# Last LayerNorms of a two-layer graph and expert model: inverse root split between ScalarE and VectorE instead of GpSimd's power

## The chip, the cores and the metric

The kernel runs on one core of a Trainium2 chip, as one program. The metric is the device time of one execution in microseconds (us), the median of several runs. The engines are named as in the profile: PE is TensorE, DVE VectorE, ACT ScalarE, POOL GpSimd, SP SyncE.

## The reference

The input `x` is 32 graphs of 256 nodes with 128 features. Each of two layers is a graph step and then a mixture of experts:

```python
x = x + _L0_gnn_ref(_layernorm(x), adj, ...)
x = x + _L0_ffn_ref(_layernorm(x), ...)   # 8 experts, top 2, hidden 512, gelu
x = x + _L1_gnn_ref(_layernorm(x), adj, ...)
x = x + _L1_ffn_ref(_layernorm(x), ...)   # 16 experts, top 2, hidden 256, relu
```

The change is in the end of the last of them, which norms the sum once more:

```python
sel = jnp.take_along_axis(expert_out, topk_idx[:, :, :, None], axis=2)
moe = jnp.sum(topk_w[..., None] * sel, axis=2)
y = x + moe
mu = jnp.mean(y, axis=-1, keepdims=True)
var = jnp.var(y, axis=-1, keepdims=True)
return (y - mu) / jnp.sqrt(var + EPS) * gamma + beta
```

## The kernel before, in words

The 8192 tokens are 64 tiles of 128 rows, two tiles to a graph. They lie in SBUF all the time (`xs`, and `kept` for the normed copy). An expert layer is done in chunks of graphs: the first layer's chunks have 20, 20 and 24 tiles, the second's 20, 20, 12 and 12 (`SECOND_CHUNKS`). For one chunk:

- `Route` (DVE) ranks the logits and gives each token two slots.
- `Scatter.pool` (L1098) writes each normed tile to two sets of rows of `x_rows` in HBM, sorted by expert, with one indirect DMA per tile and choice on POOL's queue.
- `Experts` loops over tiles of 128 sorted rows. PE transposes a tile (L984), ACT copies it (L1042), PE makes the hidden layer (L994), ACT applies bias and relu (L1058, two instructions of 128x128), PE projects (L1002), DVE adds the bias (L1079), and SP stores pairs of tiles to `y_rows` (L967). SP also loads each tile's expert weights `e_W` (L1036). The second layer's last chunk has 39 such tiles.
- `LastNorm` takes the second layer's chunk back. `pool_gather` (L1627) gathers for each graph four tiles of `y_rows` with four indirect DMAs on POOL into a ring of four graphs (`l_y`). It waits for all stores of the chunk, and for `moe_done` of the graph four before.

`LastNorm.vector` does this for a graph on DVE: weigh and add the two experts' rows ("first" L1670, "moe" L1675, each for two tiles), `bn_stats` (L1680), `bn_aggr` (L1687), variance plus eps (`l_var_eps`, L1693), and add beta to x (L1699). For a pair of graphs then comes: POOL raises the four columns of `l_var_eps` to the power -0.5 (`pool_powers`, L1638) giving `l_rstd`; DVE makes `l_neg_mean` (L1707); ACT norms four tiles (L1649, "normed"); DVE multiplies by gamma (L1711) and adds (L1716); SP stores `out_x`.

Each engine runs its instructions in order. The order is set before the run: every step is a generator that yields a planned time (a table of start times and strides, `LAST` and `TILES`, plus a `lag` of each step), and `weave` merges all steps of an engine by these times. So LastNorm's instructions of one chunk stand between the expert tiles of the chunks after it. Order on an engine is fixed, and an instruction that waits holds all that stand behind it.

```python
lag = dict(first=1.27, moe=1.48, stats=1.57, meanvar=1.88, var_eps=1.96, x_beta=0.37, powers=2.31, neg_mean=2.38,
           normed=2.54, scaled=2.81, result=2.83, store=3.11)
```

Of the kernel before, what the change touches and what calls it, by code (L numbers as in the profile page):

```python
# [6 lines left out]
ACT = mybir.ActivationFunctionType  # L7
# [1557 lines left out]
class LastNorm:  # L1565

    lag = dict(first=1.27, moe=1.48, stats=1.57, meanvar=1.88, var_eps=1.96, x_beta=0.37, powers=2.31, neg_mean=2.38,
# [3 lines left out]
    def __init__(self, sem, sb, c, w, xs, kept, route, experts, layer, out_dram, B):  # L1573
# [18 lines left out]
        self.rstd_done = sem("l_rstd_done")  # L1592
        self.neg_mean_done = sem("l_neg_mean_done")
# [35 lines left out]

    def pool_powers(self, pool, chunk, clock):  # L1630
        first, graphs = self.graphs(chunk)
        for n in graphs[1::2]:
            pair = n // 2
            yield clock[n - first + self.lag["powers"]]
            pool.wait_ge(self.var_eps_done, n + 1)
            if pair >= 2:
                pool.wait_ge(self.normed_done, pair - 1)
            pool.tensor_tensor(self.rstd[:, pair % 2], self.var_eps[:, pair % 2], self.c.neg_half[:, 0:4], ALU.pow  # L1638
                               ).then_inc(self.rstd_done, 1)

# [12 lines left out]
    def vector(self, dve, chunk, clock, n):  # L1653
        first, lag = chunk.first // 2, self.lag
        pair, second = n // 2, n % 2
# [35 lines left out]
        if pair >= 2:  # L1691
            dve.wait_ge(self.rstd_done, pair - 1)
# [8 lines left out]
        if second:  # L1701
            yield due("neg_mean")
            dve.wait_ge(self.rstd_done, pair + 1)
            if pair >= 2:
                dve.wait_ge(self.normed_done, pair - 1)
            means = self.meanvar[:, n % 4 - 1:n % 4 + 1, :, 0].rearrange("p n t -> p (n t)")
            dve.scalar_tensor_tensor(self.neg_mean[:, pair % 2], means, -1.0, self.rstd[:, pair % 2], ALU.mult,  # L1707
                                     ALU.mult).then_inc(self.neg_mean_done, 1)
# [82 lines left out]
def whole(nc, sem, sb, psum, w, out_dram, scratch, B, T):  # L1791
# [5 lines left out]
    first = RoutedLayer(sem, sb, w, "b_", ["L0_ffn_Wg", "L0_ffn_bg", "L0_ffn_W1", "L0_ffn_b1", "L0_ffn_W2",  # L1797
                                           "L0_ffn_b2"], 0, logits, T, True)
# [12 lines left out]
    plan = Plan(first.chunks, second.chunks)  # L1811
# [26 lines left out]
    with nc.Block() as block:  # L1838
# [34 lines left out]
        def _(pool):  # L1873
# [4 lines left out]
                  *[last.pool_powers(pool, k, plan.last[k.number]) for k in second.chunks],  # L1878
# [24 lines left out]
        def _(act):  # L1903
# [6 lines left out]
                  *[last.scalar(act, k, plan.last[k.number]) for k in second.chunks])  # L1910
# [48 lines left out]
```

## Time and profile before

| | |
|---|---|
| median of 3 runs | 1110.51 us (1109.72 to 1110.85) |
| the profiled execution's own time | 1108.59 us |
| its span in the trace | 1106.0 us |
| busy share of PE, DVE, ACT, POOL | 83%, 63%, 62%, 58% |
| instructions in the trace | 28003 |

The span is what the trace covers, and 2.59 us of the execution lie around it. A difference in the span is compared with the profiled execution, and carried to the median as it is.

### The profile page before, as it was taken

How to read it: one execution, taken by the hardware profiler on the slowest of the kernel's cores; microseconds unless marked ns; L12 is line 12 of the kernel's file. 1: busy time of each engine (PE TensorE's matmuls, PEld its weight loads, DVE VectorE, ACT ScalarE, POOL GpSimd, SP SyncE). 2: the span in 40 equal slices, each digit the busy share in tenths (PEclk: the TensorE clock that was granted, in tenths of full speed). 3: DMA queues.
4: the chain of work that ended last, by engine and by line, in shares of the span. 5: the costliest groups of instructions: out<-in, count | busy, mean ns of one | idle time of the engine just before them, and what ended most of it. 6: DMA issues, size and time to landing. Idle time of an engine off the chain costs nothing.

```text
span 1106.0 us, 28003 instructions
## 1 busy us (share of the span) xinstructions
PE 919.8 (83%) x6619; PEld 828.6 (75%) x6619; DVE 692.5 (63%) x2848; ACT 684.6 (62%) x2093; POOL 647.0 (58%) x670
## 2 busy tenths in 40 slices
PE   6999999998997999878998887988867877877800
PEld 4999788888997999868888786877757766766600
DVE  4888888874321475456578456689678763266654
ACT  2555655556553577777877775777767764666621
POOL 2332248877777571044542766767866677766673
PEclk9999999999998999989999995999999998999955
DMA  6556244537886885344675633766435775878721
GB/s 185 203 206 223 77 123 132 131 98 224 243 246 184 238 250 160 112 136 135 177 202 150 179 122 89 201 178 180 150 111 157 218 231 175 237 202 230 218 76 51
DMA packets 216252, 189.11 MB, mean 171 GB/s; under 512 B 32289, under 2 KB 184865, under 8 KB 215969
## 3 DMA queue, kind: packets, MB, share of 16 engines
q1 hardware_dynamic: 199712, 153.75, 47.8%
q0 software_dynamic: 16384, 33.59, 10.4%
q8 instruction: 62, 1.02, 0.4%
q14 instruction: 94, 0.76, 0.3%
HBM read 130.82 MB, written 56.43 MB: 169 GB/s over the span
## 4 chain that ended last, share of the span: by engine, by line
PE 49%; issue 18%; POOL 14%; DVE 7%; ACT 6%; DMA 1%; SPq 1%; ACTq 1%; DVEq 1%; POOLq 0%
PE bank L1002 17%; PE bank L994 15%; POOL x_rows L1098 6%; PE bank L476 2%; PE bank L417 2%; POOL l_y L1627 2%; PE bank L984 2%; PE bank L1397 2%; POOL a_powers L397 2%; ACT e_hidT L1058 2%; PE bank L440 1%; POOL c_powers L1365 1%; PE bank L1423 1%; PE bank L231 1%; POOL m_y L1140 1%
## 5 line engine op out<-in xcount | busy, mean ns | idle before, releaser
L994 PE MATMUL bank<-e_xT,e_W 128*128 128x128 f32 x1944 | 282.9, 282 | 13.2 <-ACT e_xT L1042 3.2
L994 PEld LDWEIGHTS bank<-e_xT,e_W 128*128 128x128 f32 x1944 | 252.7, 196 | 19.9 <-issue 9.5
L1058 ACT ACTIVATE e_hidT<-bank,b_b 128x128 f32<-128x128 f32 x596 | 170.8, 373 | 108.5 <-PE bank L994 107.4
L1002 PE MATMUL bank<-b_W,e_hidT 128*128 x1192 | 168.6, 285 | 9.9 <-ACT e_hidT L1058 7.3
L1002 PEld LDWEIGHTS bank<-b_W,e_hidT 128*128 128x128 f32 x1192 | 147.4, 194 | 16.7 <-issue 13.0
L1058 ACT ACTIVATE e_hidT<-bank,d_b 128x128 f32<-128x128 f32 x376 | 118.1, 366 | 64.8 <-PE bank L994 62.5
L1098 POOL DMA_INDIRECT x_rows<-kept,d_slot x128 | 127.8, 998 | 48.1 <-issue 35.3
L1002 PE MATMUL bank<-d_W,e_hidT 128*128 x752 | 131.3, 298 | 27.7 <-issue 14.2
L1627 POOL DMA_INDIRECT l_y<-y_rows,d_slot x128 | 126.0, 984 | 37.3 <-issue 36.1
L1098 POOL DMA_INDIRECT x_rows<-kept,b_slot x128 | 124.5, 973 | 37.4 <-issue 37.0
L1079 DVE TENSOR_TENSOR e_y<-bank,b_b 128x128 f32<-128x128 f32 x149 | 43.3, 291 | 163.1 <-PE bank L1002 159.0
L1002 PEld LDWEIGHTS bank<-d_W,e_hidT 128*128 128x128 f32 x752 | 100.4, 193 | 52.5 <-issue 49.9
L1079 DVE TENSOR_TENSOR e_y<-bank,d_b 128x128 f32<-128x128 f32 x188 | 54.3, 289 | 103.0 <-PE bank L1002 94.7
L397 POOL TENSOR_TENSOR a_powers<-a_squares,neg_half 128x6 f32<-128x6 f32 (+2 forms) x36 | 44.6, 1238 | 120.1 <-DVE a_squares L270 78.5
L984 PE MATMUL bank<-ident,e_x 128*128 128x128 f32 x337 | 94.6, 281 | 12.6 <-DMA e_x<-x_rows 6.2
L1365 POOL TENSOR_TENSOR c_powers<-c_squares,neg_half 128x2 f32<-128x2 f32 (+1 forms) x43 | 37.8, 880 | 92.9 <-DVE c_squares L270 69.8
L1140 POOL DMA_INDIRECT kept<-y_rows,b_slot x64 | 62.4, 976 | 27.6 <-issue 16.9
L1042 ACT COPY e_xT<-bank 128x128 f32<-128x128 f32 x188 | 50.1, 267 | 37.6 <-PE bank L984 34.6
L1140 POOL DMA_INDIRECT m_y<-y_rows,b_slot x64 | 63.0, 984 | 17.8 <-issue 17.6
L417 PE MATMUL bank<-a_aggT,a_W1w 128*128 128x256 f32 x256 | 69.0, 394 | 2.4 <-DVE a_b L183 1.1
L476 PE MATMUL bank<-a_W,a_act_hid 128*128 128x128 f32 x512 | 62.5, 275 | 0.4 <-ACT a_act_hid L489 0.4
L984 PEld LDWEIGHTS bank<-ident,e_x 128*128 128x128 f32 x337 | 49.3, 146 | 15.5 <-issue 7.9
(175 smaller groups left out, 1852.9 us busy)
## 6 DMA issues: line engine op xcount, KB each, us to landing
e_W<-in_L_ffn_W SPq DMA_DIRECT2D x149, 256.0 KB
e_W<-in_L_ffn_w SPq DMA_DIRECT2D x188, 128.0 KB
e_x<-x_rows SPq DMA_DIRECT2D x165, 128.0 KB
y_rows<-e_y SPq DMA_DIRECT2D x165, 128.0 KB
x_rows<-kept SPq DMA_DIRECT2D x22, 512.0 KB, 4.5
a_adj<-in_adj SPq DMA_DIRECT2D x32, 256.0 KB, 2.9
c_adj<-in_adj SPq DMA_DIRECT2D x32, 256.0 KB
xs<-in_x SPq DMA_DIRECT2D x32, 128.0 KB
```

Source lines behind the costliest of these rows:

```text
L397: pool.tensor_tensor(self.powers[:, s % 2, own], self.squares[:, s % 2, own], self.c.neg_half[:, own], ALU.pow).then_inc(self.powers_done, 1)
L417: mm = pe.matmul(self.hid_ps[k][:, 256 * (j % 2):256 * (j % 2) + 256], self.c.a_W1w[:, P * j:P * j + P], self.aggT[:, n % 2], start=True, ...
L476: mm = pe.matmul(self.out_ps[:, P * h:P * h + P], self.act_hid[:, n % 2, 256 * j + P * h:256 * j + P * h + P], c.a_W2[:, j], start=(j == 0 ...
L984: pe.transpose(self.tile_ps[n % 2][:, 0:P], self.x[:, self.row(n)], self.c.ident[:]).then_inc(self.x_turned, 1)
L994: mm = pe.matmul(self.hidT_ps[n % 2][:, P * k:P * k + P], self.W1[:, w, P * k:P * k + P], self.xT[:, n % 2], start=True, stop=True)
L1002: mm = pe.matmul(self.tile_ps[n % 2][:, 256:256 + D], self.hidT[:, n % 2, P * k:P * k + P], layer.W2[:, k * D:][:, bass.ds(column, D)], st ...
L1042: copy(self.xT[:, n % 2], self.tile_ps[n % 2][:, 0:P]).then_inc(self.xT_done, 1)
L1058: op = act.activation(self.hidT[:, n % 2, P * k:P * k + P], self.hidT_ps[n % 2][:, P * k:P * k + P], ACT.Gelu if layer.gelu else ACT.Relu, ...
L1079: dve.tensor_tensor(self.y[:, self.row(n)], self.tile_ps[n % 2][:, 256:256 + D], layer.b2[:, bass.ds(column, D)], ALU.add).then_inc(self.y ...
L1098: pool.indirect_dma_start(chunk.x_dram, bass.IndirectOffsetOnAxis(ap=chunk.layer.slot[:, t, k:k + 1], axis=0), self.kept[:, t], None).then ...
L1140: pool.indirect_dma_start(rows, None, chunk.y_dram, bass.IndirectOffsetOnAxis(ap=self.layer.slot[:, 2 * n + t, k:k + 1], axis=0)).then_inc ...
L1627: pool.indirect_dma_start(self.y[:, n % self.RING, m], None, chunk.y_dram, bass.IndirectOffsetOnAxis(ap=self.layer.slot[:, 2 * n + m // 2, ...
```

## The change

For all chunks of the second layer but its first (20, 12 and 12 tiles, 22 graphs, 11 pairs), `pool_powers` is no longer issued. ACT takes the square root of `l_var_eps` at the planned time of the power (`scalar_roots`), and DVE inverts it in place ahead of `l_neg_mean`, and waits for its own reciprocal. The five pairs of the first chunk stay on POOL. `on_pool` is the number of these pairs.

```diff
--- before.py
+++ after.py
@@ -1566,6 +1566,7 @@
 
 
 
+
     lag = dict(first=1.27, moe=1.48, stats=1.57, meanvar=1.88, var_eps=1.96, x_beta=0.37, powers=2.31, neg_mean=2.38,
                normed=2.54, scaled=2.81, result=2.83, store=3.11)
     RING = 4
@@ -1590,6 +1591,9 @@
         self.meanvar_done = sem("l_meanvar_done")
         self.var_eps_done = sem("l_var_eps_done")
         self.rstd_done = sem("l_rstd_done")
+        self.root_done = sem("l_root_done")
+        self.inverted = sem("l_inverted")
+        self.on_pool = layer.chunks[0].T // 4
         self.neg_mean_done = sem("l_neg_mean_done")
         self.normed_done = sem("l_normed_done")
         self.scaled_done = sem("l_scaled_done")
@@ -1627,6 +1631,13 @@
                 pool.indirect_dma_start(self.y[:, n % self.RING, m], None, chunk.y_dram, bass.IndirectOffsetOnAxis(
                     ap=self.layer.slot[:, 2 * n + m // 2, m % 2:m % 2 + 1], axis=0)).then_inc(self.y_in[n % self.RING], 16)
 
+    def wait_read(self, eng, pair):
+
+        if pair < self.on_pool:
+            eng.wait_ge(self.rstd_done, pair + 1)
+        else:
+            eng.wait_ge(self.root_done, pair + 1 - self.on_pool)
+
     def pool_powers(self, pool, chunk, clock):
         first, graphs = self.graphs(chunk)
         for n in graphs[1::2]:
@@ -1637,6 +1648,15 @@
                 pool.wait_ge(self.normed_done, pair - 1)
             pool.tensor_tensor(self.rstd[:, pair % 2], self.var_eps[:, pair % 2], self.c.neg_half[:, 0:4], ALU.pow
                                ).then_inc(self.rstd_done, 1)
+
+    def scalar_roots(self, act, chunk, clock):
+        first, graphs = self.graphs(chunk)
+        for n in graphs[1::2]:
+            pair = n // 2
+            yield clock[n - first + self.lag["powers"]]
+            act.wait_ge(self.var_eps_done, n + 1)
+            act.wait_ge(self.normed_done, pair - 1)
+            act.activation(self.rstd[:, pair % 2], self.var_eps[:, pair % 2], ACT.Sqrt).then_inc(self.root_done, 1)
 
     def scalar(self, act, chunk, clock):
         first, graphs = self.graphs(chunk)
@@ -1689,7 +1709,7 @@
         yield due("var_eps")
         dve.wait_ge(self.meanvar_done, n + 1)
         if pair >= 2:
-            dve.wait_ge(self.rstd_done, pair - 1)
+            self.wait_read(dve, pair - 2)
         dve.tensor_scalar(self.var_eps[:, pair % 2, 2 * second:2 * second + 2], self.meanvar[:, n % 4, :, 1], LN_EPS,
                           None, ALU.add).then_inc(self.var_eps_done, 1)
         yield due("x_beta")
@@ -1700,9 +1720,12 @@
                           ).then_inc(self.x_beta_done, 1)
         if second:
             yield due("neg_mean")
-            dve.wait_ge(self.rstd_done, pair + 1)
+            self.wait_read(dve, pair)
             if pair >= 2:
                 dve.wait_ge(self.normed_done, pair - 1)
+            if pair >= self.on_pool:
+                dve.reciprocal(self.rstd[:, pair % 2], self.rstd[:, pair % 2]).then_inc(self.inverted, 1)
+                dve.wait_ge(self.inverted, pair + 1 - self.on_pool)
             means = self.meanvar[:, n % 4 - 1:n % 4 + 1, :, 0].rearrange("p n t -> p (n t)")
             dve.scalar_tensor_tensor(self.neg_mean[:, pair % 2], means, -1.0, self.rstd[:, pair % 2], ALU.mult,
                                      ALU.mult).then_inc(self.neg_mean_done, 1)
@@ -1875,7 +1898,7 @@
                   *[mlp.pool(pool, plan.mlp, n) for n in range(B)],
                   *[attention.pool_powers(pool, clock, segment) for clock, segment in zip(plan.attention, segments)],
                   *[combine.pool_powers(pool, k, plan.combine[k.number]) for k in first.chunks],
-                  *[last.pool_powers(pool, k, plan.last[k.number]) for k in second.chunks],
+                  last.pool_powers(pool, second.chunks[0], plan.last[second.chunks[0].number]),
                   *[scatter.pool(pool, k, plan.scatter[k.number], k.index) for k in chunks],
                   *[combine.pool_gather(pool, k, plan.gather[k.number]) for k in first.chunks],
                   *[last.pool_gather(pool, k, plan.last[k.number]) for k in second.chunks])
@@ -1907,7 +1930,8 @@
                   *[combine.scalar(act, k, plan.combine[k.number], n) for k in first.chunks for n in k.graphs()],
                   *[route.scalar(act, k, plan.route[k.number][14]) for k in chunks],
                   *[experts.scalar(act, k, plan.experts[k.number]) for k in chunks],
-                  *[last.scalar(act, k, plan.last[k.number]) for k in second.chunks])
+                  *[last.scalar(act, k, plan.last[k.number]) for k in second.chunks],
+                  *[last.scalar_roots(act, k, plan.last[k.number]) for k in second.chunks[1:]])
 
         @block.vector
         def _(dve):
```

Line numbers below the first added line shift: the gathers are L1631 in the changed kernel, "normed" L1669, the root L1659, the reciprocal L1727.

Where it moves instructions. On POOL, at the end of the program, where the gathers of the last chunk are issued (the row that waits for the four `e_y_out` is that chunk's first). Before:

```order
L1627 DMA l_y<-y_rows,d_slot 128x128 [waits e_y_out3,e_y_out2,l_moe_done,e_y_out1,e_y_out0]
L1627 DMA l_y<-y_rows,d_slot 128x128 x3
L1627 DMA l_y<-y_rows,d_slot 128x128 [waits l_moe_done]
L1627 DMA l_y<-y_rows,d_slot 128x128 x2
L1638 TENSOR_TENSOR l_rstd<-l_var_eps,neg_half 128x4 [waits l_normed_done,l_var_eps_done]
L1627 DMA l_y<-y_rows,d_slot 128x128
L1627 DMA l_y<-y_rows,d_slot 128x128 [waits l_moe_done]
L1627 DMA l_y<-y_rows,d_slot 128x128 x3
L1627 DMA l_y<-y_rows,d_slot 128x128 [waits l_moe_done]
L1627 DMA l_y<-y_rows,d_slot 128x128
L1638 TENSOR_TENSOR l_rstd<-l_var_eps,neg_half 128x4 [waits l_normed_done,l_var_eps_done]
```

With the change:

```order
L1631 DMA l_y<-y_rows,d_slot 128x128 [waits e_y_out3,e_y_out2,l_moe_done,e_y_out1,e_y_out0]
L1631 DMA l_y<-y_rows,d_slot 128x128 x3
L1631 DMA l_y<-y_rows,d_slot 128x128 [waits l_moe_done]
L1631 DMA l_y<-y_rows,d_slot 128x128 x3
L1631 DMA l_y<-y_rows,d_slot 128x128 [waits l_moe_done]
L1631 DMA l_y<-y_rows,d_slot 128x128 x3
```

The powers are gone, and nothing but gathers is left on POOL from there to the end; only the ring's wait `l_moe_done` stands between them.

On ACT, among the expert tiles of the chunk of 12 tiles before the last, where the first of the moved pairs stands (`e_hidT` is a relu, `e_xT` a copy). Before:

```order
L1058 ISA
L1058 ACTIVATE e_hidT<-bank,d_b 128x128
L1058 ISA
L1058 ACTIVATE e_hidT<-bank,d_b 128x128
L1042 COPY e_xT<-bank 128x128
L940 TENSOR_LOAD r_offset
L1058 ISA
L1058 ACTIVATE e_hidT<-bank,d_b 128x128
L1058 ISA
L1058 ACTIVATE e_hidT<-bank,d_b 128x128
L1042 COPY e_xT<-bank 128x128
L1649 ACTIVATE kept<-kept,l_neg_mean,l_rstd 128x128 x4
L940 TENSOR_LOAD r_offset
```

With the change:

```order
L1058 ISA
L1058 ACTIVATE e_hidT<-bank,d_b 128x128
L1058 ISA
L1058 ACTIVATE e_hidT<-bank,d_b 128x128
L1042 COPY e_xT<-bank 128x128
L1659 ACT_TABLE_LOAD
L1659 ACTIVATE l_rstd<-l_var_eps 128x4
L940 TENSOR_LOAD r_offset
L1058 ISA
L1058 ACTIVATE e_hidT<-bank,d_b 128x128
L1058 ISA
L1058 ACTIVATE e_hidT<-bank,d_b 128x128
L1042 COPY e_xT<-bank 128x128
L1669 ACTIVATE kept<-kept,l_neg_mean,l_rstd 128x128 x4
```

A table load and the root stand one expert tile ahead of "normed". It is the only table load that is added in the whole program (31 in place of 30), and no later one follows. Six of the 11 roots stand between expert tiles like this, the last five behind the last relu.

On DVE, at the very end of the program, with the change:

```order
L1700 BN_STATS l_stats<-kept 128x6 [waits l_moe_done]
L1700 BN_STATS l_stats<-kept 128x6
L1707 BN_AGGR l_meanvar<-l_stats 128x2 [waits l_neg_mean_done,l_stats_done]
L1707 BN_AGGR l_meanvar<-l_stats 128x2
L1713 TENSOR_SCALAR l_var_eps<-l_meanvar 128x2 [waits l_root_done,l_meanvar_done]
L1719 TENSOR_TENSOR xs<-xs,l_beta 128x256
L1727 RECIPROCAL l_rstd<-l_rstd 128x4 [waits l_normed_done,l_root_done]
L1730 SCALAR_TENSOR_TENSOR l_neg_mean<-l_meanvar,l_rstd 128x4 [waits l_inverted]
```

Before, `l_neg_mean` waited directly for L1638's power on POOL (`l_rstd_done`), and the reciprocal was not there; "x_beta" (`xs<-xs,l_beta`) stood at the same place.

## Rows read from the trace of the kernel before

**Rows 1.** The page: engines' shares of the chain that ended last

```profile
PE 49%; issue 18%; POOL 14%; DVE 7%; ACT 6%; DMA 1%; SPq 1%; ACTq 1%; DVEq 1%; POOLq 0%
```

**Rows 2.** Windows: start:end, length, busy us (x instructions) of each engine, granted TensorE clock, DMA share, GB/s

```profile
1075.00:1106.00 31.00, 0.00 (x0) 0.00 (x0) 13.79 (x53) 4.94 (x12) 13.29 (x14) 0.50 0.18 49
```

**Rows 3.** Timeline of POOL: start, length, instruction, [idle before <- what ended it]

```profile
1039.95 1.13 POOL L1638 TENSOR_TENSOR l_rstd<-l_var_eps,neg_half 128x4 f32<-128x4 f32 x1 [2.40 <-DVE l_var_eps L1693]
...
1056.84 1.01 POOL L1627 DMA_INDIRECT l_y<-y_rows,d_slot  x1 [0.68 <-issue]
...
1085.55 0.95 POOL L1627 DMA_INDIRECT l_y<-y_rows,d_slot  x1 [0.31 <-issue]
1086.52 1.04 POOL L1638 TENSOR_TENSOR l_rstd<-l_var_eps,neg_half 128x4 f32<-128x4 f32 x1
1087.75 1.01 POOL L1627 DMA_INDIRECT l_y<-y_rows,d_slot  x1 [0.18 <-issue]
1089.07 0.95 POOL L1627 DMA_INDIRECT l_y<-y_rows,d_slot  x1 [0.31 <-issue]
1093.93 1.14 POOL L1638 TENSOR_TENSOR l_rstd<-l_var_eps,neg_half 128x4 f32<-128x4 f32 x1 [3.92 <-DVE l_var_eps L1693]
```

**Rows 4.** Timeline of DVE, the last two gathered graphs

```profile
1085.50 0.63 DVE L1670 SCALAR_TENSOR_TENSOR kept<-l_y,d_weight,kept 128x128 f32<-128x128 f32 x2 [2.43 <-DMA l_y<-y_rows,d_slot]
1087.60 0.16 DVE L1707 SCALAR_TENSOR_TENSOR l_neg_mean<-l_meanvar,l_rstd 128x4 f32<-128x4 f32 x1 [1.46 <-POOL l_rstd L1638]
...
1089.47 0.76 DVE L1711 TENSOR_TENSOR kept<-kept,l_gamma 128x256 f32<-128x256 f32 x2 [0.62 <-ACT kept L1649]
...
1091.58 0.62 DVE L1670 SCALAR_TENSOR_TENSOR kept<-l_y,d_weight,kept 128x128 f32<-128x128 f32 x2
...
1093.68 0.17 DVE L1693 TENSOR_SCALAR l_var_eps<-l_meanvar 128x2 f32<-128x2 f32 x1
1093.76 0.42 DVE L1699 TENSOR_TENSOR xs<-xs,l_beta 128x256 f32<-128x256 f32 x1
1095.11 0.16 DVE L1707 SCALAR_TENSOR_TENSOR l_neg_mean<-l_meanvar,l_rstd 128x4 f32<-128x4 f32 x1 [0.93 <-POOL l_rstd L1638]
```

**Rows 5.** Chain that ended last, 970 to 1000 us: its shares by line

```profile
by line: PE bank L1002 32.4%; PE bank L994 21.3%; issue 13.0%; DMA e_W<-in_L_ffn_w 9.7%; SPq L958 6.2%; PE bank L984 4.8%; ACT e_xT L1042 2.6%; ACT kept L1649 2.0%; SPq L940 1.8%; SPq L1036 1.6%; ACTq L940 1.5%; SPq L967 1.3%; DVE e_y L1079
```

**Rows 6.** Groups: line, engine, instruction, count | busy us, mean ns | idle before <- releaser

```profile
L1670 DVE SCALAR_TENSOR_TENSOR kept<-l_y,d_weight,kept 128x128 f32<-128x128 f32 x64 | 19.4, 345 | 7.5 <-DMA l_y<-y_rows,d_slot 7.4
```

**Rows 7.** Groups by line and form, on ACT

```profile
L735 ACT ACTIVATE r_gap_exp<-r_gap 128x12 f32<-128x12 f32 x2 | 0.4, 206 | 0.0
```

**Rows 8.** Timeline of ACT around the place of the first new root

```profile
976.79 0.27 ACT L1042 COPY e_xT<-bank 128x128 f32<-128x128 f32 x1 [0.30 <-PE bank L984]
977.28 0.63 ACT L1058 ACTIVATE e_hidT<-bank,d_b 128x128 f32<-128x128 f32 x2 [0.22 <-PE bank L994]
978.20 0.27 ACT L1042 COPY e_xT<-bank 128x128 f32<-128x128 f32 x1 [0.30 <-PE bank L984]
978.37 1.65 ACT L1649 ACTIVATE kept<-kept,l_neg_mean,l_rstd 128x128 f32<-128x128 f32 x4
```

**Rows 9.** Groups by line and form, on DVE

```profile
L1530 DVE RECIPROCAL c_inv_sum<-c_e_sum 128x2 f32<-128x2 f32 x32 | 5.0, 155 | 0.0
```

**Rows 10.** Timeline of ACT at an earlier table load

```profile
522.49 1.28 ACT L1465 ACT_TABLE_LOAD   x1
523.79 0.60 ACT L1465 ACTIVATE c_e<-c_score,c_neg_max,c_powers 128x256 f32<-128x256 f32 x1
```

**Rows 11.** Timeline of PE over the same stretch

```profile
977.30 0.71 PE L1002 MATMUL bank<-d_W,e_hidT 128*128 x4 [0.15 <-issue]
...
980.91 0.71 PE L1002 MATMUL bank<-d_W,e_hidT 128*128 x4 [0.94 <-ACT e_xT L1042]
```

**Rows 12.** Timeline of ACT at the place of the sixth new root

```profile
1040.97 0.27 ACT L1042 COPY e_xT<-bank 128x128 f32<-128x128 f32 x1 [0.26 <-PE bank L984]
1042.18 0.63 ACT L1058 ACTIVATE e_hidT<-bank,d_b 128x128 f32<-128x128 f32 x2 [0.94 <-PE bank L994]
```

## The prediction, made before the changed kernel ran

> **What bounds the kernel now.** I read the chain that ended last first, since it tells which engine to look at. Over the whole span it is PE's for half, and POOL has 14% of it [rows 1]. The windows say where that 14% counts: in the last 31 us PE does nothing, its last instructions being over before, and POOL is busy for 13.29 us, with the DMA engines at a share of 0.18 [rows 2]. So the end is not limited by bytes. It is a series of instructions on POOL.
>
> POOL's timeline shows them. The starts of the last chunk's 24 gathers run from 1056.84 to 1089.07, one after the other [rows 3]. Where a power stands between two gathers, they are 2.20 us apart (1085.55 to 1087.75). The first gather starts 0.68 us after its forerunner's end, the others 0.31 us or less, so it had to wait for something else: it is the one that waits for the stores of the last expert tiles. It can therefore start no earlier than PE and the stores allow, however early POOL is free.
>
> DVE's timeline shows what hangs on the gathers: the last graph but one is begun at 1085.50, after 2.43 us of idle time that the gather's DMA ended, and the last graph at 1091.58, 2.51 us after the start of the last gather [rows 3, 4]. Then comes a fixed tail: variance, power on POOL, `l_neg_mean`, norm, gamma, store.
>
> Before 1054 PE leads the chain. From 970 to 1000 nearly all of it is PE, with SP's queue and the weight loads that stand behind it [rows 5]; POOL has no share in that list. Each piece there follows from the one before, so what PE loses there arrives at the end.
>
> **The change, part by part.**
>
> 1. *Powers between the last chunk's gathers.* Three stand there (at 1065, 1075 and 1086; the third is in [rows 3]). Without powers, the plain distance is (1089.07 - 1056.84 - 3 x 2.20) / 20 = 1.28 us. Each power costs 2.20 - 1.28 = 0.92, three cost 2.76 us. All of it is on the path, if DVE keeps up (see the third case below). Gain: 2.8.
>
> 2. *Powers before 1056.* The other seven stand in front of gathers whose data DVE does not wait for, since in the whole program it waited 7.4 us for gathered rows [rows 6], and three waits behind 1060 (the last, 2.43 us, is in [rows 4]) make up all of it. With the powers go POOL's waits for the variance, such as 2.40 us at 1039.95 [rows 3]. POOL will run up to four graphs ahead, and then stand at the ring or at the wait for the stores. Cover: the store of the last tiles. Gain: 0. Were this cover gone, one power of 0.92 more would count.
>
> 3. *The end.* Before, `l_var_eps` starts at 1093.68 and `l_neg_mean` at 1095.11, 1.43 us later [rows 4]. Now: the root can start where the power did, 0.25 after `l_var_eps`. No root is in the trace. The nearest row is the exponential of 128x12 at 206 ns [rows 7]; above it lies "normed" of 128x128, four in 1.65 us or 0.41 each [rows 8]. I take 0.21, as 4 columns are near to 12. It ends at 0.46. DVE meanwhile adds beta until 0.50 (1094.18) and can then invert; the nearest reciprocal is 128x2 at 155 ns [rows 9]. With 0.04 for its own semaphore `l_neg_mean` starts at 0.70. Gain: 1.43 - 0.70 = 0.7; with a root of 0.41 it would be 0.6. From there on nothing changes.
>
> 4. *The table load.* The compiled order has one load more, ahead of the first root. The load of before takes 1.28, and the next instruction starts 0.02 behind it [rows 10]. ACT reaches the place at 977.06 (976.79 + 0.27), between expert tiles [rows 8]. The load and the root take 1.30 + 0.21 = 1.51. ACT was idle for 0.22 and 0.30 before the next relu and copy, which is 0.52 of cover; then comes "normed", 1.65 us long, and behind it PE already waits 0.94 us for ACT, in place of 0.15 [rows 11]. So the rest, 1.51 - 0.52 = 1.0, is PE's. It lies on the path, because the chain from there to 1054 is without slack [rows 5]. Bounds: 0 if a later wait of PE for something else swallows it, 1.5 with no cover. Loss: 1.0.
>
> 5. *The other roots.* Five more stand between expert tiles, 0.21 us each. At the sixth ACT has copied at 1041.24 and its next relu starts at 1042.18 [rows 12]; the root fits in. Its wait for the variance, on which ACT's relus would queue, is over: the power on POOL started at 1039.95 because the variance was there, 1.3 us earlier [rows 3], and this is the least distance of the six. Cost: 0.
>
> 6. *The reciprocals.* 0.155 us and a short wait each on DVE, 11 times. DVE is busy for 63% of the span, and 0.2 us more in each pair of graphs, which takes over 10 us of gathers, I count as covered by its idle time. If DVE had none left between tiles, six times 0.2 or 1.2 us would come on top. The last one is in part 3. Cost: 0.
>
> Sum: -2.8 - 0.7 + 1.0 = **-2.5 us**, for the profiled execution 1108.6 - 2.5 = 1106.1. It ran 1.9 us under the median of the three runs. Against the median 1110.5 it gives **1108.0**, 0.23% less. About 0.2% (2.2 us) is what a measurement of this kernel can tell from no change, so my forecast sits just across that line.
>
> A rule of the Trainium skill speaks against part 4. "ScalarE: Activation LUTs", section "What ACT_TABLE_LOAD costs", gives 1283 ns for the load, as the row has, and adds a drain of some 1380 ns, 2.66 us for each switch. By it the sum would be -1.1. The trace does not bear it out: the instruction before the load at 522.49 and the one behind it are next to it.
>
> **Rivals.**
>
> *The load costs PE nothing.* PE is later held by loads of weights at the change of chunk (9.7% of the chain from 970 to 1000) [rows 5]; if these came by the queue's own time, 1.0 us of delay would be swallowed. Against it: those loads stand on SP's queue behind a store that waits for PE's last tile. Time: 1110.5 - 3.5 = 1107.0.
>
> *DVE becomes the bound of the end.* Four gathers now take 4 x 1.28 = 5.13 us. For a graph that ends a pair DVE needs: first 0.63, reciprocal and wait 0.2, from `l_neg_mean` to gamma 1.87 (1087.60 to 1089.47, held by "normed"), and from there to the next graph's start 2.11 (1091.58) [rows 4]. Sum 4.81, only 0.3 us to spare. If hops make it 0.5 longer in the end, part 1 shrinks by some 0.5: 1108.5.
>
> *A second pause behind the load*, as long as the load itself: a further 1.28 with no cover. Sum -1.2, time 1109.3. The table loaded in [rows 10] shows no such pause, but it belongs to another function. In the Trainium skill this is the drain of the section named above.
>
> *The gathers are not paced by POOL*, and take as long without the powers. Then only 0.7 - 1.0 is left: 1110.8. Against it: the 2.20 around each power.
>
> *Slower: each root holds the expert tiles.* The power was a third engine's; now DVE stops at the reciprocal for a root that stands behind relus on ACT, and its e_y, on which PE's transposes wait, queue behind. Priced as the hold behind "normed" (0.94 - 0.15 = 0.79 us of PE) [rows 11], six roots cost 4.7 us in place of 0: -2.5 + 4.7 = +2.2, time 1112.7. It decides from 0.42 us a root. Against it is the room in [rows 12].
>
> **Chances.** The forecast (1107.2 to 1108.8) 0.52; load swallowed 0.15; DVE bound 0.12; pause behind the load 0.10; gathers not paced by POOL 0.06; slower 0.05. Faster by over 0.2% is 0.32 of the forecast's 0.52 (its own spread crosses the line), the 0.15, and 0.05 of the rest: 0.52. Slower 0.05. The same: 0.43. The range goes down to the swallowed load with part 2's one power beside it (1107.0 - 0.9, and 0.3 for the root's bounds), and up past the pause behind the load, where the cover of part 4 may be gone as well (1109.3 + 0.5) and part 1 lose as much again: 1105.8 to 1110.4. Outside remain the gathers not paced by POOL, the slower case and little of the others.
>
> **What would show it.** POOL: no power behind the first chunk's five, the last chunk's gathers 1.28 apart throughout, the last about 32.2 - 2.8 = 29.4 us after the first (before: 32.2), and the first at about 1057.8. ACT: one ACT_TABLE_LOAD near 977 with the root directly behind, and PE's project next waiting some 1.9 us in sum around 980. End: `l_neg_mean` 0.7 us after the last `l_var_eps`. I am wrong if the first gather of the last chunk starts no later than before (load swallowed), if idle time ended by the root shows on DVE before 1054, or if the last gather's data find DVE still at work.

## The result, and the profile after

The changed kernel takes 1103.37 us (median of 15 runs, 1096.88 to 1105.77), the kernel before 1110.22 us in the same comparison (15 runs, 1103.75 to 1115.33). The ratio is 0.9929, with a 95% interval from 0.9912 to 0.9946: 7.9 us less, between 6.0 and 9.8. The ratio is not the quotient of the two medians, which lie 6.85 us apart (0.9938); where it matters, both are given below. Runs over 1.5% above the fastest of the same kernel are left out as slow, here and below, which concerns only two of e3's twelve. I had forecast 2.5 us less and a range of 1105.8 to 1110.4. The sign was right, the size was not.

The profiled execution of after took 1105.57 us, its span is 1103.9 us. It can't be held against the span of before as a whole: at expert tile 136 of the second layer (all tiles here are counted from 0, by the starts of `e_y` on DVE), three tiles ahead of the first new instruction, it is already 4.6 us late, and nothing is changed before that place. In what follows I therefore compare stretches that begin and end at the same instructions.

The last chunk's gathers, from POOL's timeline of after (start, duration, engine, line, operation, and in brackets the idle time before it and what ended it):

```profile
1061.91 1.12 POOL L1631 DMA_INDIRECT l_y<-y_rows,d_slot  x1 [14.15 <-DMA y_rows<-e_y]
1063.33 0.94 POOL L1631 DMA_INDIRECT l_y<-y_rows,d_slot  x1 [0.31 <-issue]
1064.58 0.94 POOL L1631 DMA_INDIRECT l_y<-y_rows,d_slot  x1 [0.30 <-issue]
...
1088.83 0.94 POOL L1631 DMA_INDIRECT l_y<-y_rows,d_slot  x1 [0.30 <-issue]
1090.07 0.95 POOL L1631 DMA_INDIRECT l_y<-y_rows,d_slot  x1 [0.30 <-issue]
1091.33 0.94 POOL L1631 DMA_INDIRECT l_y<-y_rows,d_slot  x1 [0.30 <-issue]
```

The first waits 14.15 us for the last stores, so POOL is not what holds it. The last starts 29.42 us after the first, where it was 32.2 [rows 3]: that is part 1 as forecast. Next, DVE's timeline for the last graph:

```profile
1093.86 0.62 DVE L1690 SCALAR_TENSOR_TENSOR kept<-l_y,d_weight,kept 128x128 f32<-128x128 f32 x2 [0.20 <-DMA l_y<-y_rows,d_slot]
...
1095.96 0.17 DVE L1713 TENSOR_SCALAR l_var_eps<-l_meanvar 128x2 f32<-128x2 f32 x1
1096.03 0.42 DVE L1719 TENSOR_TENSOR xs<-xs,l_beta 128x256 f32<-128x256 f32 x1
1096.40 0.18 DVE L1727 RECIPROCAL l_rstd<-l_rstd 128x4 f32<-128x4 f32 x1
1096.61 0.16 DVE L1730 SCALAR_TENSOR_TENSOR l_neg_mean<-l_meanvar,l_rstd 128x4 f32<-128x4 f32 x1
1098.49 0.76 DVE L1734 TENSOR_TENSOR kept<-kept,l_gamma 128x256 f32<-128x256 f32 x2 [1.72 <-ACT kept L1669]
1099.17 0.75 DVE L1739 TENSOR_TENSOR xs<-kept,xs 128x256 f32<-128x256 f32 x2
```

`l_neg_mean` starts 0.65 us after `l_var_eps`, before it was 1.43 [rows 4], forecast was 0.70. The wait of 0.20 us for the gather at its start says that DVE is nearly, but not quite, the bound of this stretch. ACT's two instructions in between (ACT's timeline of after):

```profile
1096.16 0.20 ACT L1659 ACTIVATE l_rstd<-l_var_eps 128x4 f32<-128x4 f32 x1 [4.66 <-DVE l_var_eps L1713]
1096.81 1.65 ACT L1669 ACTIVATE kept<-kept,l_neg_mean,l_rstd 128x128 f32<-128x128 f32 x4 [0.44 <-DVE l_neg_mean L1730]
```

So far the steps give what was forecast. The rest is behind them. The chain that ended last closes like this, in before:

```profile
1093.89 1.19 POOLq L1838
...
1097.66 0.42 DVE xs L1716
1098.08 0.34 DVEq L1838
```

and in after:

```profile
1099.17 0.42 DVE xs L1739
1099.59 0.33 DVEq L1861
```

The last piece of the chain ends at 1098.42 in before and at 1099.92 in after, and the spans end at 1106.0 and 1103.9. So 7.6 us lay behind the listed chain, and now 4.0. Neither the chain nor the timelines show what fills this time, since the page doesn't count an engine's closing instructions as busy. The trace has records of them. These are the last ones of POOL and SP (start in us, duration in ns, engine, operation, line; their zero is up to 0.2 us off that of the timelines, so only distances are read):

```
before
1093.93  1144 POOL TENSOR_TENSOR   L1638   the last power
1093.89 10420 POOL DRAIN           L1838   ends 1104.31
1100.63     7 SP   DRAIN           L1838
1104.36    17 POOL EVENT_SEMAPHORE L1838   end of the span 1106.03
after
1091.18   944 POOL DMA_INDIRECT    L1631   the last gather
1076.88 24462 POOL DRAIN           L1861   ends 1101.34
1101.99     7 SP   DRAIN           L1861
1102.02    17 POOL EVENT_SEMAPHORE L1861   end of the span 1103.71
```

At the end of its part of the program POOL has a DRAIN, a closing instruction after which the engine meets the others. In both kernels it ends 9.2 us after POOL's last instruction has ended (1095.07 to 1104.31; 1092.12 to 1101.34). The program ends 1.7 us after the later of two things: this DRAIN, and SP's, which follows the store of the result. In before POOL's is the later by 3.7 us. The last power of 1.14 us is POOL's last instruction, and it waits for the variance of the last pair, 3.92 us after the last gather. With the power gone, POOL's last instruction is the gather, its 9.2 us begin 3.9 + 1.1 us earlier in respect to the gathers, and now SP's is the later by 0.65 us. From the last gather's start to the end of the span it was 16.96 us; now it is 12.54. That is -4.4 where part 3 had -0.7. It has two parts: 3.7 us is POOL's lead over SP in before, which is gone, and SP's DRAIN itself comes 0.75 us sooner after the last gather (10.81 in place of 11.56). That second part is the forecast gain.

The table load, from ACT's timeline of after:

```profile
981.45 0.27 ACT L1042 COPY e_xT<-bank 128x128 f32<-128x128 f32 x1 [0.30 <-PE bank L984]
981.73 1.28 ACT L1659 ACT_TABLE_LOAD   x1
983.03 0.21 ACT L1659 ACTIVATE l_rstd<-l_var_eps 128x4 f32<-128x4 f32 x1
983.14 0.61 ACT L1058 ACTIVATE e_hidT<-bank,d_b 128x128 f32<-128x128 f32 x2
983.64 0.26 ACT L1042 COPY e_xT<-bank 128x128 f32<-128x128 f32 x1
983.79 1.65 ACT L1669 ACTIVATE kept<-kept,l_neg_mean,l_rstd 128x128 f32<-128x128 f32 x4
```

what it does to PE (PE's timeline):

```profile
980.54 0.71 PE L1002 MATMUL bank<-d_W,e_hidT 128*128 x4 [0.15 <-issue]
...
984.15 0.71 PE L1002 MATMUL bank<-d_W,e_hidT 128*128 x4 [0.93 <-ACT e_xT L1042]
...
986.35 0.71 PE L1002 MATMUL bank<-d_W,e_hidT 128*128 x4 [0.94 <-ACT e_xT L1042]
...
987.76 0.71 PE L1002 MATMUL bank<-d_W,e_hidT 128*128 x4 [0.15 <-issue]
```

where before has, for the first and the last of these tiles (139 and 143),

```profile
975.88 0.71 PE L1002 MATMUL bank<-d_W,e_hidT 128*128 x4 [0.15 <-issue]
...
982.33 0.71 PE L1002 MATMUL bank<-d_W,e_hidT 128*128 x4 [0.15 <-issue]
```

and to DVE (DVE's timeline):

```profile
983.27 0.18 DVE L1727 RECIPROCAL l_rstd<-l_rstd 128x4 f32<-128x4 f32 x1 [1.07 <-ACT l_rstd L1659]
...
984.08 0.29 DVE L1079 TENSOR_TENSOR e_y<-bank,d_b 128x128 f32<-128x128 f32 x1
```

It stands where it was expected, with the root 0.02 us behind it. PE waits 0.93 + 0.94 us, 1.87 in sum (forecast: some 1.9). DVE waits 1.07 us for the root, which I had not priced. In before the second of PE's two waits is there too, and the first is 0.15, so PE loses 0.78. From tile 139 to tile 143 PE takes 7.22 us in place of 6.45, and so do the starts of `e_y`: +0.8, where part 4 had +1.0. From 136 to 140 the starts of `e_y` take 6.98 us in place of 5.66, +1.3. But the `e_y` of tile 140, at 984.08, is one that stands behind the held reciprocal on DVE; 0.5 us of the 1.3 is that hold, and it is gone at tile 143.

### The profile page after: what moved, and what is told of

Same layout as the page of the kernel before. It is cut to its first block, busy times and chain, and to the rows that moved or that the text cites. A ratio compares the mean times of both kernels' runs of the same rounds, so it can differ in the third digit from the quotient of the medians.

```text
span 1103.9 us, 28015 instructions
## 1 busy us (share of the span) xinstructions
PE 928.8 (84%) x6619; PEld 837.8 (76%) x6619; DVE 694.2 (63%) x2859; ACT 688.2 (62%) x2105; POOL 634.9 (58%) x659
## 4 chain that ended last, share of the span: by engine, by line
PE 54%; issue 17%; POOL 12%; DVE 7%; ACT 5%; DMA 2%; SPq 1%; ACTq 1%; DVEq 0%; POOLq 0%
PE bank L1002 19%; PE bank L994 16%; POOL x_rows L1098 6%; PE bank L476 3%; PE bank L984 2%; PE bank L417 2%; PE bank L1397 2%; POOL a_powers L397 2%; POOL l_y L1631 2%; ACT e_hidT L1058 2%; PE bank L1423 2%; PE bank L231 1%; PE bank L440 1%; POOL c_powers L1365 1%; ACT L1465 1%
## 5 line engine op out<-in xcount | busy, mean ns | idle before, releaser
L994 PE MATMUL bank<-e_xT,e_W 128*128 128x128 f32 x1944 | 285.8, 284 | 10.8 <-DMA e_W<-in_L_ffn_w 3.0
L994 PEld LDWEIGHTS bank<-e_xT,e_W 128*128 128x128 f32 x1944 | 255.6, 198 | 16.6 <-issue 7.7
L1631 POOL DMA_INDIRECT l_y<-y_rows,d_slot x128 | 125.4, 980 | 59.9 <-issue 35.3
```

The costliest lines, as they stand in the source:

```text
L994: mm = pe.matmul(self.hidT_ps[n % 2][:, P * k:P * k + P], self.W1[:, w, P * k:P * k + P], self.xT[:, n % 2], start=True, stop=True)
L1631: pool.indirect_dma_start(self.y[:, n % self.RING, m], None, chunk.y_dram, bass.IndirectOffsetOnAxis(ap=self.layer.slot[:, 2 * n + m // 2, ...
```

## The experiments

The comparison kernel is before, run on the same chip. Most kernels need one thing that the change doesn't have: a list of the pairs (0 to 15) whose power stays on POOL, with counts to fit. All of them are the changed kernel with this edit, and differ in the list:

```diff
-        self.on_pool = layer.chunks[0].T // 4
+        self.on_pool = list(range(5)) + [15]
...
-            eng.wait_ge(self.root_done, pair + 1 - self.on_pool)
+            eng.wait_ge(self.root_done, self.nth(pair))
...
+    def nth(self, pair):
+        return sum((q in self.on_pool) == (pair in self.on_pool) for q in range(pair + 1))
...
-                  last.pool_powers(pool, second.chunks[0], plan.last[second.chunks[0].number]),
+                  *[last.pool_powers(pool, k, plan.last[k.number]) for k in second.chunks],
```

`pool_powers` and `scalar_roots` each skip the pairs that aren't theirs. What was measured stands in one table, in us. "Gathers" is from the start of the last chunk's first gather to that of its last, "end" from there to the end of the span, "DRAIN" from the end of POOL's last instruction to the end of its DRAIN, "load" the expert tiles 136 to 140, "139-143" those four tiles, "middle" the tiles 140 to 187.

| kernel | median (runs) | ratio to before, 95% | gathers | end | DRAIN | load | 139-143 | middle |
|---|---|---|---|---|---|---|---|---|
| before | 1110.22 (15) | | 32.22 | 16.96 | 9.24 | 5.66 | 6.45 | 76.01 |
| after | 1103.37 (15) | 0.9929 (0.9912 to 0.9946) | 29.42 | 12.54 | 9.22 | 6.98 | 7.22 | 75.04 |
| e1_last_power_back | 1106.49 (12) | 0.9978 (0.9955 to 1.0) | 29.05 | 16.98 | 9.24 | 6.98 | 7.22 | 75.17 |
| e2_only_last_root | 1105.08 (12) | 0.9946 (0.9924 to 0.9969) | 32.18 | 12.60 | 9.22 | 5.99 | 6.48 | 79.47 |
| e3_early_load | 1099.6 (10) | 0.9936 (0.9907 to 0.9965) | 29.18 | 12.52 | 9.22 | 6.33 | 6.45 | 74.39 |
| e4_changed_again | 1102.96 (6) | 0.9926 (0.9899 to 0.9953) | 29.29 | 12.53 | 9.22 | 6.93 | 7.25 | 75.39 |
| e5_seven_early_roots | 1109.48 (12) | 0.9988 (0.997 to 1.0006) | 32.35 | 16.92 | 9.24 | 6.94 | 7.21 | 73.99 |
| e6_three_mid_powers | 1104.06 (1) | | 32.12 | 12.52 | 9.22 | 6.94 | 7.22 | 74.11 |
| e7_late_pool_op | 1109.83 (1) | | 29.59 | 16.54 | 9.22 | 6.94 | 7.21 | 73.92 |
| e8_before_again | 1111.39 (1) | | 32.37 | 17.09 | 9.24 | 5.66 | 6.48 | 76.91 |
| e9_seven_holds | 1101.26 (6) | 0.9932 (0.9895 to 0.9969) | 29.65 | 12.50 | 9.22 | 7.23 | 7.24 | 76.38 |
| e10_seven_free_powers | 1100.17 (8) | 0.9943 (0.9913 to 0.9973) | 29.35 | 12.61 | 9.22 | 6.94 | 7.25 | 75.28 |
| e11_seven_holds_again | 1102.0 (1) | | 29.29 | 12.58 | 9.22 | 6.94 | 7.22 | 74.68 |
| e12_seven_free_powers_again | 1106.72 (1) | | 29.46 | 12.46 | 9.22 | 7.02 | 7.25 | 79.25 |

Where nothing that they hold is changed, the gathers repeat within 0.6 us and the end within 0.2, so they tell more than the medians: the runs of one kernel lie up to 14 us apart. The stretch from 139 to 143 repeats within 0.04 us: 6.45 to 6.48 in the four kernels that have no load there, 7.21 to 7.25 in the ten that have it.

**e1_last_power_back.** Only the last pair's power is back on POOL (the list above, with 15 in it).

> The changed kernel with one thing undone: the power of the last pair of graphs is on POOL again. Theory A (POOL's closing drain): the trace of both kernels has a DRAIN of POOL at the end of the program that ends 9.2 us after POOL's last instruction, and the program's end waits for it. With the power as POOL's last instruction the drain ends 9.2 us after the power again, about 3 us after SP is through, and the span from the start of the last gather to the end is 16.2 to 17.0 us in place of 12.6. Loss against the changed kernel 3.5 to 4.3 us, ratio to before about 0.996. Theory B (only the hop through POOL, as predicted): loss 0.7 us, that stretch 13.3 us, ratio 0.993 or 0.994.

The end is 16.98 us again and the DRAIN 9.24, and gathers and load are as in after. POOL's timeline of e1, its last instruction:

```profile
1092.70 1.14 POOL L1655 TENSOR_TENSOR l_rstd<-l_var_eps,neg_half 128x4 f32<-128x4 f32 x1 [3.92 <-DVE l_var_eps L1721]
```

The single instruction is worth 4.4 us in the profile. In time, 2.4 us is left of the gain of 7.9 by the ratios, 3.8 of 6.9 by the medians; e1's median is 3.5 us over that of the changed kernel on the same chip (e4). The first theory holds.

**e2_only_last_root.** The mirror image: before, with only the last pair on ACT and DVE (`self.on_pool = list(range(15))`).

> The kernel before with only the last pair of graphs done by square root on ACT and reciprocal on DVE; the other 15 powers stay on POOL, and the table load falls into ACT's idle time in the end. Theory A (closing drain): the drain starts to count at the last gather, so the stretch from the start of the last gather to the end falls from 16.9 to 12.6 us, ratio about 0.996. Theory B (hop): it falls to 16.2 us, ratio 0.999 to 1.000.

The end is 12.60 us with the gathers unchanged at 32.18. One root in place of one power gives 0.9946, 6.0 us less (3.4 to 8.4; 5.2 by the medians), which holds the 4.4. It even contains the table load, which costs nothing there, since ACT idles (ACT's timeline):

```profile
1097.19 1.28 ACT L1667 ACT_TABLE_LOAD   x1
1101.69 0.20 ACT L1667 ACTIVATE l_rstd<-l_var_eps 128x4 f32<-128x4 f32 x1 [3.21 <-DVE l_var_eps L1721]
```

**e3_early_load.** After, with a square root of ones that nobody reads on ACT some 50 us earlier, at a place where ACT has nothing to do, so that the load comes there:

```diff
+    def scalar_early(self, act, due):
+        yield due
+        act.wait_ge(self.c.made, 2)
+        act.activation(self.early[:], self.c.ones[:], ACT.Sqrt)
...
+                  last.scalar_early(act, plan.experts[second.chunks[2].number][0] - 0.01))
```

> The changed kernel with one more instruction: a square root of one column of ones on ACT, ahead of the expert tiles of the chunk of 12 tiles before the last, where ACT is idle for 4.5 us (929.1 to 933.5 in the changed kernel's trace). The table load moves there. If the load costs PE what the tile times say (from the tile at 977 to the one at 984 the changed kernel loses 1.3 us against before), that loss goes, PE's wait around 984 is near 0.3 us in sum over the one behind normed, and the time falls by 1.0 to 1.3 us against the changed kernel (ratio to before lower by 0.001). If the loss is swallowed at the change of chunk (the two traces differ by only 0.3 us from that tile to the last one), the hold at 984 goes too, but the time stays.

ACT's timeline of e3, the load in its new place:

```profile
917.95 1.28 ACT L1662 ACT_TABLE_LOAD   x1
919.25 0.20 ACT L1662 ACTIVATE l_early<-ones 128x1 f32<-128x1 f32 x1
922.39 0.27 ACT L1042 COPY e_xT<-bank 128x128 f32<-128x128 f32 x1 [2.94 <-PE bank L984]
```

and the first root in its old one:

```profile
970.68 0.27 ACT L1042 COPY e_xT<-bank 128x128 f32<-128x128 f32 x1 [0.30 <-PE bank L984]
970.85 0.21 ACT L1673 ACTIVATE l_rstd<-l_var_eps 128x4 f32<-128x4 f32 x1
971.36 0.63 ACT L1058 ACTIVATE e_hidT<-bank,d_b 128x128 f32<-128x128 f32 x2 [0.30 <-issue]
```

ACT still idles for 2.94 us behind the load. The tiles 139 to 143 take 6.45 us, exactly as in before, though the root is in its place: the whole 0.8 is the load's, and the root there costs nothing. (From 136 to 140 e3 takes 6.33, and e2, which has neither root nor load there, 5.99; what they have over 5.66 lies mostly ahead of tile 139.) The times don't tell e3 from the changed kernel: its median is 3.4 us under e4's, its ratio 0.001 above. The forecast fall of 1.0 to 1.3 us is not seen. If one had to ship a version it would be this one, on the strength of the stretch alone.

**e4_changed_again.** The changed kernel unaltered, to have its own spread on the same chip.

> The changed kernel itself, unaltered, on the chip of the other three, so that they can be set against it and not only against the kernel before. Expected: ratio to before 0.993, as in the first comparison, and a stretch from the start of the last gather to the end of 12.6 us whatever the time of the whole.

0.9926 beside 0.9929, and each stretch within 0.4 us of the first profile of after.

**e5_seven_early_roots.** Roots only for the pairs 5 to 11, before the last chunk (`self.on_pool = list(range(5)) + [12, 13, 14, 15]`).

> Only the seven pairs whose powers stood before the last chunk's gathers are moved to ACT and DVE; the last four powers are on POOL as before. The end is then that of the kernel before: 32.2 us from the first to the last of the last chunk's gathers, and 17.0 from there to the end. What is left is the effect on the expert tiles. As predicted (powers there worth nothing, the table load 1.0 us of PE, the other roots nothing): 1.0 us slower than before, ratio 1.001, and the 51 tiles from the root's first place to the last tile take 82 to 83 us, with 6.9 to 7.0 us for the four around the load in place of 5.7. If POOL's running ahead helps the expert tiles, the ratio is below 1.000.

Gathers and end are those of before, as they must be, and the load costs its 0.8 us (7.21). Yet the time is no longer than before's: 0.9988, that is -1.3 us (-3.3 to +0.7), and the 51 tiles take 80.93 us where I expected 82 to 83. A loss of 0.8 that reaches the end is just outside this interval. Either the loss is swallowed on its way, which is the first rival of the prediction, or something in the middle gives it back; e5 can't tell which. The profile has the difference between the tiles 140 and 187, 73.99 us here and 76.01 in before, of which 0.5 is the held `e_y` at tile 140.

**e6_three_mid_powers.** After with the powers of the pairs 12, 13 and 14 back (`self.on_pool = list(range(5)) + [12, 13, 14]`).

> The changed kernel with the three powers back that stood between the last chunk's gathers; the very last pair stays on ACT and DVE. By part 1 of the prediction each costs 0.92 us between two gathers: from the first to the last gather 32.2 us in place of 29.3, and from the last gather to the end 12.6 us, unchanged. If the gathers are paced by something else the first stretch is the same 29.3.

The gathers take 32.12 us again, with the end at 12.52. POOL's timeline of e6 at the first of the three:

```profile
1064.43 0.94 POOL L1631 DMA_INDIRECT l_y<-y_rows,d_slot  x1 [0.30 <-issue]
1065.40 1.04 POOL L1655 TENSOR_TENSOR l_rstd<-l_var_eps,neg_half 128x4 f32<-128x4 f32 x1
1066.64 1.01 POOL L1631 DMA_INDIRECT l_y<-y_rows,d_slot  x1 [0.20 <-issue]
```

Three powers are 32.12 - 29.42 = 2.7 us, 0.9 each, in the stretch that leads to the last gather. Part 1 is shown.

**e7_late_pool_op.** After, with one tiny instruction on POOL that does nothing for the result and waits for the last `l_neg_mean`:

```diff
+    def pool_late(self, pool, due):
+        yield due
+        pool.wait_ge(self.neg_mean_done, self.B // 2)
+        pool.memset(self.late[:], 0.0)
```

> The changed kernel with one more instruction, a memset of 128x4 on POOL that waits for the last l_neg_mean and is needed by nobody. If the closing drain counts from POOL's last instruction whatever this is, it ends 9.2 us after the memset, and since the memset comes 5.3 us after the last gather's start, the stretch from there to the end is about 16.7 us in place of 12.6. If the drain belongs to the gathers or to the power alone, the stretch stays at 12.6.

This separates the DRAIN from the power. POOL's timeline of e7:

```profile
1090.87 0.94 POOL L1632 DMA_INDIRECT l_y<-y_rows,d_slot  x1 [0.30 <-issue]
1096.35 0.10 POOL L1673 MEMSET l_late<- 128x4 f32 x1 [4.53 <-DVE l_neg_mean L1744]
```

and the closing records, as above:

```
1096.16   102 POOL MEMSET          L1673
1096.15  9340 POOL DRAIN           L1875   ends 1105.49
1101.47     7 SP   DRAIN           L1875
1105.53    17 POOL EVENT_SEMAPHORE L1875   end of the span 1107.22
```

The result is stored as early as in after (SP's DRAIN starts 10.79 us after the last gather's start, 10.81 in after), and still the end is 16.54 us long. An instruction of 0.10 us that touches no DMA costs 4.0 us, because 9.2 us of DRAIN begin behind it.

**e8_before_again.** Before, unaltered, for a second profile.

> The kernel before, once more, for a second profile: how far its own stretches vary. Expected: 32.2 us from the first to the last of the last chunk's gathers and 17.0 from there to the end, within 0.2 us, while the 51 expert tiles before them may differ by some us from the 81.7 of the first profile.

End 17.09, gathers 32.37, load 5.66: the stretches of before repeat, the middle within 0.9. The first gather starts 3.4 us after the last `e_y` here, 2.7 in the first profile.

**e9 to e12** ask for the middle. All are the changed kernel with something on POOL at the seven places where the earlier powers stood. e9 and e11 have the wait without a power, e10 and e12 a power without the wait (on a constant, into a buffer that is read by nobody):

```diff
+            yield clock[n - first + self.lag["powers"]]
+            pool.wait_ge(self.var_eps_done, n + 1)
+            pool.wait_ge(self.normed_done, pair - 1)
```

```diff
+            yield clock[n - first + self.lag["powers"]]
+            pool.tensor_tensor(self.late_out[:, 4 * pair - 20:4 * pair - 16], self.c.four[:], self.c.neg_half[:, 0:4], ALU.pow)
```

> The kernel after, but POOL waits at the seven places of the earlier powers (pairs 5 to 11) for l_var_eps and for normed, as the powers did, and has no power there. Read: the stretch from the 140th to the 187th expert tile of the second layer (starts of e_y on DVE), which took 76.0 and 76.9 us in two profiles of before and 79.5 with these powers on POOL, and 73.9 to 75.4 in seven profiles without them. Theory A, what counted was that gathers and row stores queue behind a waiting POOL: over 76, and a time about 1 us above after's (ratio to before about 0.994). Theory B, what counted was the power itself or something else that went with it (its port, its cost): 73.9 to 75.4, ratio as after's 0.993.

> The kernel after, with a power of a constant 128x4 into an unused buffer on POOL at the same seven places, with no wait. Theory A (the hold): 73.9 to 75.4 us for the stretch and after's time. Theory B (the power itself): over 76 us and about 1 us more in time. If both e9 and e10 stay under 75.5, the middle's difference needs hold and power together or was chance between profiles.

> The kernel of e9 once more, for a second profile: the stretch within 0.8 us of e9's if the profiles can be compared to that, on the same side of 76.

> The kernel of e10 once more, for a second profile: the stretch within 0.8 us of e10's, on the same side of 76.

They miss their aim, and tell why. The waits give 76.38 and then 74.68 us, the powers 75.28 and then 79.25: twice the same kernel lies further apart than before and after, and both repeats are outside the 0.8 us that I had expected. I had read 76.0 to 79.5 against 73.9 to 75.4 as a difference between kernels; it isn't safe. The windows from tile 140 to 187 show what goes with it. Before (length, busy time of PE, PEld, DVE, ACT and POOL, then PE's granted clock, the DMA share and GB/s):

```profile
978.14:1054.15 76.01, 60.29 (x416) 50.07 (x415) 47.49 (x197) 48.28 (x162) 52.84 (x54) 1.00 0.76 212
```

after:

```profile
983.93:1058.97 75.04, 61.96 (x412) 52.52 (x412) 48.42 (x202) 48.54 (x166) 42.73 (x44) 0.95 0.76 211
```

and e12:

```profile
980.76:1060.01 79.25, 62.88 (x412) 53.84 (x412) 48.34 (x202) 48.56 (x167) 48.67 (x50) 0.94 0.73 201
```

The granted clock was 1.00, 0.95 and 0.94 there. The two longest stretches, 79.25 in e12 and 79.47 in e2, are the two with 0.94. What can be said: before had the best clock of all profiles in this stretch and was still 1 us longer than after; and at 0.98 before (e8) took 76.91 us, the five kernels with neither wait nor power 73.99, 74.11, 73.92, 75.39 and 75.17 (e5, e6, e7, e4, e1), e3 74.39, and e11 with the waits 74.68. These figures favour the kernels with the load by 0.5 us, since their stretch begins with the late `e_y` of tile 140. From tile 143 to 187 before and e8 take 70.98 and 71.85 us, after 70.51, the five kernels 69.40 to 70.84. In time, e9 and e10 (0.9932 and 0.9943) can't be told from after. So neither the wait nor the power alone brings a loss that shows.

## Why the prediction was wrong

**The step that failed is part 3, "The end"**, at its last sentence: "From there on nothing changes." It was sized at -0.7 and measured -4.4. The hop from `l_var_eps` to `l_neg_mean` was right (0.65 for a forecast 0.70). What was wrong is that the end of the kernel before hangs on it. I followed the chain of the data, variance, norm, gamma, store, and took what lies behind as fixed. But POOL's DRAIN, not the store, ended the kernel before, and it ends 9.2 us after POOL's last instruction. Without the last power this instruction is the last gather, which waits for nothing of DVE's results of the last pair. The gain is bounded by the store: SP's DRAIN is then the last one, 0.65 us behind POOL's, and this one does hang on the hop. So the 4.4 is 3.7 of POOL's lead, which I had put at nothing, and the 0.7 that I had. e1, e2 and e7 show it: the end is long when POOL's last instruction waits for DVE, even for a memset, and short when it doesn't. The earlier instructions of POOL play no part in this, as e6 shows.

There was a sign of it in the profile of before: the chain ends at 1098.4 and the span at 1106.0. Of these 7.6 us the store up to SP's DRAIN takes 2.2 and what follows the last DRAIN 1.7, in before as in after; the other 3.7 had no owner, and I did not ask.

**Part 1** (-2.8): right in mechanism and size. The last chunk's gathers take 29.05 to 29.65 us in nine profiles without powers between them, 32.12 to 32.37 in the five with them, and e6 alone switches it. The rival that DVE becomes the bound is nearer than it seems: 0.20 us of waiting was left.

**Part 4** (+1.0): the loss on PE is there, sized a little high: +0.8 from tile 139 to 143, all of it the load's, as e3 shows. Load and root are 1.51 us, so the cover was 0.7 and not 0.52. That the loss reaches the end of the program is not shown, and the first rival, that it is swallowed, is not refuted. The sign that I had named for it, the start of the first gather, can't be read: from tile 136 it comes after 84.4 and 85.9 us in the two profiles of before, after 84.8 in after and 83.6 in e5. No pause came behind the load: the root started 0.02 us after it. This rival, and with it the drain of some 1380 ns that the Trainium skill gives under "ScalarE: Activation LUTs", "What ACT_TABLE_LOAD costs", is refuted for this place: had the pause been there, PE would by my estimate have lost another 1.3 us or so among those four tiles.

**Part 2** (0): the cover named, the store of the last tiles, is there. The first gather starts 2.7 to 2.8 us after the last `e_y` in before and in after alike, and in ten other profiles; e10 has 3.1 and e8 3.4. But with the powers something else may have gone from the expert tiles. e5 has -1.3 us in time where the load alone, if its loss reached the end, would give +0.8, a difference of -2.1 (-4.1 to -0.1). What it is, or whether it is anything, stays open: e9 to e12 found it neither in the wait nor in the power, and two profiles of one kernel differ by as much.

**Parts 5 and 6** (0 and 0): no loss is seen. Of the six reciprocals among the expert tiles one waited 1.07 us (behind the load), one 0.18, four not at all. The slower case, +4.7 for the roots, is excluded by e5, whose interval ends at +0.7.

The sum by what was measured is -2.8 - 4.4 + 0.8 = -6.4 us. It lies within what the interval of the ratio gives (-9.8 to -6.0) and near the difference of the medians (-6.85). Whether the 1.5 us between it and the middle of the interval are anything is not shown.

## What to carry to other kernels

Compare the end of the chain of waits with the end of the span. If several microseconds lie between them, look at the closing records of each engine: the engine whose last instruction comes late, POOL above all, may end the program instead of the last store. An instruction that depends on the last results should not be put on POOL, however short it is; here a 0.10 us memset cost 4.0 us. Begin and end a measured stretch at instructions that nothing else holds, or check a second pair: here an `e_y` that stood behind another wait made 0.8 us look like 1.3. And before a difference of one or two microseconds in a stretch is read as a kernel's, profile the same kernel twice.

## What the runs showed of the hardware

- POOL's closing DRAIN ended 9.22 to 9.24 us after POOL's last instruction in all fourteen profiles, whether this was an indirect DMA, a power or a memset. The one at the start of the program took 0.17 to 0.18 us, the one after the engines have met 0.30. SP's took 7 ns. The span ended 1.7 us after the later of POOL's and SP's closing DRAIN, again in all fourteen. All these kernels issue indirect DMAs on POOL; whether a kernel without them has this DRAIN was not tried. The Trainium skill, "VectorE: DVE Perf Modes", "The DRAIN you can't avoid", gives the DRAINs of pre- and postamble as some 12 ns on all engines; SP's 7 ns is of that order, POOL's closing one is not. It carries the line of the program's own block end (L1838), so it may not be one of those that the page means.
- A table load was directly followed by the root, 0.02 us after it (after, and the root of ones in e3). A square root of 128x4 took 0.20 to 0.21 us, the reciprocal of 128x4 0.16 to 0.18.
- Runs of one kernel spread with the granted clock: of 60 runs of before the ten with a mean of 0.935 or less took 1113.6 us on average, the fifteen with 0.943 or more 1107.2.
